# Routing of the last row tile spread over expert tiles 0 to 2, spare rows copied by two queues, only the last expert's tiles counted downwards

### What is the reference?

```python
x = x + adj @ (layernorm(x) * gnn_W)                # x: 3327 x 256, adj: 3327 x 3327
n = layernorm(x)
gate = n @ Wg + bg                                  # 8 experts
w, idx = softmax(top_k(gate, 2)), top_k index
h = relu(n @ W1[e] + b1[e])                         # 256 -> 1024
y = h @ W2[e] + b2[e]                               # 1024 -> 256
x = x + sum over the two chosen e of w[e] * y[e]
```

### What was edited?

`gate` of the last row tile stands in the middle of `up(1)`, its `rank` between the two halves of `down(0)`, its `passed` after two of the eight chunks of `up(2)`. VectorE does `choose` and `mark` before `hidden(1)` and `positions` after it. ScalarE's `gate_in` moves to between two halves of `hidden_hi(0)`. Four of the eight copies of spare rows are issued by SyncE, four by ScalarE. The tables count the tiles of experts 0 to 6 upwards, those of the last expert downwards, with four more operations.

```diff
@@ -276,9 +276,8 @@
         differs = pool_w[:, 1340:1340 + TILES]
         zneed = pool_w[:, 1380:1380 + TILES].bitcast(i32)
         code = pool_w[:, 1984:1985 + TILES].bitcast(i32)
-        start_e, end_e = pool_w[:, 256:256 + E], pool_w[:, 288:288 + E]
-        ends = pool_w[:, 960:960 + TILES]
-        in_next, moved = pool_w[:, 813:813 + E], pool_w[:, 788:788 + E]
+        turned, short = (pool_w[:, 896 + 64 * i:896 + 64 * i + TILES] for i in range(2))
+        in_pair, counts_all, apart = pool_w[:, 788:789], pool_w[:, 256:257 + E], pool_w[:, 288:288 + E]
         padat = pool_w[:, 470:470 + E].bitcast(i32)
         sexp, ssum, srec, wn, wt = (
             pool_w[:, 1800 + 4 * n:1804 + 4 * n].rearrange("p (s h) -> p s h", s=2) for n in range(5))
@@ -429,7 +428,7 @@
                 def all_there():
 
                     sp.wait_ge(pads_known, 1)
-                    pad(sp, range(E))
+                    pad(sp, range(E // 2))
                     sp.wait_ge(pad_st, 16 * E)
                     for s in range(2):
                         sp.wait_ge(sent[s], 32 * PAIRS)
@@ -538,8 +537,8 @@
                     src = wst[:, u % 2, :] if u < KD else wst[:, u % 2, :].rearrange("p (c d) -> p c d", c=4)
                     nc.scalar.activation(dst, src, ACT.Copy).then_inc(w_hi, 1)
 
-                def hidden_hi(t, s):
-                    for a in range(KB):
+                def hidden_hi(t, s, chunks=range(KB)):
+                    for a in chunks:
                         act.wait_ge(h32_rdy, KB * t + a + 1)
                         need(act, y_done, NH * (t - 1))
                         nc.scalar.activation(hsp[:, s, 0, 2 * a:2 * a + 2, :], h32[:, a, :, :], ACT.Relu) \
@@ -563,6 +562,9 @@
                     if there(t - 1):
                         with have(t - 1) as u:
                             weigh(u, 1 - s, q + s - 1)
+                    if isinstance(t, int) and t == 1:
+                        act.wait_ge(pads_known, 1)
+                        pad(act, range(E // 2, E))
                     with have(t + 1) as u:
                         exps(u, 1 - s, q + s)
                         hidden_hi(u, 1 - s)
@@ -571,8 +573,9 @@
                 root(NT - 1, 1)
                 split_row(NT - 1, 1, PAIRS - 1)
                 exps(0, 0, 0)
-                hidden_hi(0, 0)
+                hidden_hi(0, 0, range(KB // 2))
                 gate_in(NT - 1)
+                hidden_hi(0, 0, range(KB // 2, KB))
                 tiles(act, tile)
 
             @block.gpsimd
@@ -733,7 +736,8 @@
                 nc.vector.memset(one_e[:, :], 1.0).then_inc(tstep, 1)
                 nc.vector.memset(taken[:, E:E + 1], 0.0).then_inc(tstep, 1)
                 nc.vector.memset(code[:, TILES:TILES + 1], 0).then_inc(tstep, 1)
-                steps[0] = 5
+                nc.vector.memset(counts_all[:, E:E + 1], 0.0).then_inc(tstep, 1)
+                steps[0] = 6
 
             def early_tables(dve, part):
 
@@ -783,17 +787,24 @@
                                                   over(thr[:, :], (P, E, KT), "p (z k) -> p z k"), ALU.is_gt))
                 step(dve, nc.vector.tensor_reduce(in_all, counts, axis=AX.X, op=ALU.add))
                 step(dve, nc.vector.tensor_tensor(filled[:, :], in_all, taken[:, 0:E], ALU.subtract))
-                step(dve, nc.vector.tensor_tensor(moved, in_next, taken[:, 0:E], ALU.subtract))
+                step(dve, nc.vector.scalar_tensor_tensor(in_pair, in_all[:, E - 1:E], -1.0, taken[:, E - 1:E], ALU.add,
+                                                         ALU.add))
+                step(dve, nc.vector.tensor_tensor(in_all, in_all, taken[:, 1:E + 1], ALU.subtract))
                 step(dve, nc.vector.tensor_tensor_scan(cum[:, :], one_e[:, :], filled[:, :], 0.0, ALU.mult,
                                                        ALU.add))
 
                 step(dve, nc.vector.tensor_tensor(ge, over(at, (P, rest, E), "p (t z) -> p t z"),
                                                   over(cum[:, :], (P, rest, E), "p (z e) -> p z e"), ALU.is_ge))
                 step(dve, nc.vector.tensor_reduce(raw, ge, axis=AX.X, op=ALU.add))
-                step(dve, nc.vector.tensor_tensor(gw, ge, over(moved, (P, rest, E), "p (z e) -> p z e"), ALU.mult))
+                step(dve, nc.vector.tensor_tensor(gw, ge, over(in_all, (P, rest, E), "p (z e) -> p z e"), ALU.mult))
                 step(dve, nc.vector.tensor_reduce(start, gw, axis=AX.X, op=ALU.add))
-                step(dve, nc.vector.scalar_tensor_tensor(start, start, in_all[:, 0:1], at, ALU.add, ALU.subtract))
-                step(dve, nc.vector.tensor_scalar(base, raw, float(CAP), -float(S), ALU.mult, ALU.add))
+                step(dve, nc.vector.scalar_tensor_tensor(start, at, taken[:, 0:1], start, ALU.add, ALU.subtract))
+
+                step(dve, nc.vector.tensor_scalar(turned[:, 0:rest], start, -2.0, in_pair, ALU.mult, ALU.add))
+                step(dve, nc.vector.scalar_tensor_tensor(turned[:, 0:rest], raw, float(E - 1), turned[:, 0:rest],
+                                                         ALU.is_equal, ALU.mult))
+                step(dve, nc.vector.tensor_tensor(start, start, turned[:, 0:rest], ALU.add))
+                step(dve, nc.vector.tensor_scalar(base, raw, float(CAP), None, ALU.mult))
                 step(dve, nc.vector.scalar_tensor_tensor(base_i[:, EARLY:TILES], start, float(S), base, ALU.mult,
                                                          ALU.add))
                 step(dve, nc.vector.tensor_scalar(e_f[:, EARLY:TILES], raw, float(E - 1), None, ALU.min))
@@ -802,17 +813,16 @@
 
 
 
-                step(dve, nc.vector.tensor_tensor(start_e, cum[:, :], filled[:, :], ALU.subtract))
-                step(dve, nc.vector.scalar_tensor_tensor(end_e, in_all, float(S), total[:, :], ALU.mult,
+                step(dve, nc.vector.tensor_copy(counts_all[:, 0:E], total[:, :]))
+                step(dve, nc.vector.tensor_tensor(apart, counts_all[:, 1:E + 1], counts_all[:, 0:E], ALU.subtract))
+                step(dve, nc.vector.tensor_tensor(gw, ge, over(apart, (P, rest, E), "p (z e) -> p z e"), ALU.mult))
+                step(dve, nc.vector.tensor_reduce(short[:, 0:rest], gw, axis=AX.X, op=ALU.add))
+                step(dve, nc.vector.scalar_tensor_tensor(short[:, 0:rest], start, float(S), short[:, 0:rest], ALU.mult,
                                                          ALU.subtract))
-                step(dve, nc.vector.scalar_tensor_tensor(end_e, end_e, float(P), start_e, ALU.is_ge, ALU.add))
-                step(dve, nc.vector.tensor_tensor(gw, over(at, (P, rest, E), "p (t z) -> p t z"),
-                                                  over(end_e, (P, rest, E), "p (z e) -> p z e"), ALU.is_lt))
-                step(dve, nc.vector.tensor_reduce(ends[:, 0:rest], gw, axis=AX.X, op=ALU.add))
-                step(dve, nc.vector.tensor_scalar(base, e_f[:, EARLY:TILES], float(1 + E), float(E - E * E), ALU.mult,
-                                                  ALU.add))
-                step(dve, nc.vector.scalar_tensor_tensor(code[:, EARLY:TILES], ends[:, 0:rest], float(E), base,
-                                                         ALU.mult, ALU.add))
+                step(dve, nc.vector.tensor_scalar(short[:, 0:rest], short[:, 0:rest], total[:, 0:1], -float(P),
+                                                  ALU.subtract, ALU.is_ge))
+                step(dve, nc.vector.scalar_tensor_tensor(code[:, EARLY:TILES], short[:, 0:rest], float(E),
+                                                         e_f[:, EARLY:TILES], ALU.mult, ALU.add))
 
                 step(dve, nc.vector.tensor_tensor(differs[:, 1:TILES], e_f[:, 1:TILES], e_f[:, 0:TILES - 1],
                                                   ALU.not_equal))
@@ -1022,7 +1032,6 @@
                         with have(t - 1) as u:
                             result(u, 1 - s, q + s - 1)
                     if isinstance(t, int) and t == 1:
-                        positions(NT - 1, 1)
                         dve.wait_ge(total_done, 1)
                         nc.vector.tensor_copy(padat[:, :], next_ps).then_inc(pads_known, 1)
                         nc.vector.tensor_tensor(total[:, :], next_ps, region[:, :], ALU.subtract) \
@@ -1031,12 +1040,14 @@
                         slot_tables(dve)
                     with have(t) as u:
                         weights(u, s)
+                    if isinstance(t, int) and t == 0:
+                        choose(NT - 1, 1, PAIRS - 1)
+                        mark(NT - 1, 1)
                     with have(t + 1) as u:
                         hidden(u, 1 - s)
                         which(u, 1 - s)
                     if isinstance(t, int) and t == 0:
-                        choose(NT - 1, 1, PAIRS - 1)
-                        mark(NT - 1, 1)
+                        positions(NT - 1, 1)
 
                 pairs(dve, body)
                 choose(NT - 2, 0, PAIRS - 1)
```

(42 more changed lines are left out.)

### Where does the old version spend its time?

One profiled execution on the slowest core, in us unless ns is written; L12 is line 12 of the kernel. 1 busy time (PEld: TensorE's weight loads), 2 busy tenths in 40 slices (PEclk: granted clock), 3 DMA queues, 4 the chain that ended last, 5 costly groups with the idle time before them and its releaser, 6 DMA issues.

```text
span 664.6 us, 18781 instructions
## 1 busy us (share of the span) xinstructions
PE 626.5 (94%) x5314; PEld 519.6 (78%) x5315; DVE 444.9 (67%) x1262; ACT 308.6 (46%) x562; POOL 289.0 (43%) x301
## 2 busy tenths in 40 slices
PE   1699999999999999999997989999999999999994
PEld 1588999999999999999985757776777777677772
DVE  5756566576665765757778776776776767786771
ACT  3757677676776743343341333333342333333331
POOL 3665655655556523122133434344443344344343
PEclk9899999999999999999997999999999999999998
DMA  8579778887877746456236545353443354344332
GB/s 284 164 262 337 258 269 305 272 291 241 294 277 266 279 170 224 172 178 203 72 69 154 110 66 71 53 77 60 65 74 62 57 79 69 58 75 73 56 55 32
DMA packets 84205, 103.54 MB, mean 156 GB/s; under 512 B 46093, under 2 KB 76363, under 8 KB 80843
## 3 DMA queue, kind: packets, MB, share of 16 engines
q1 hardware_dynamic: 71962, 85.78, 41.9%
q0 software_dynamic: 12064, 17.18, 14.4%
q10 hardware_dynamic: 144, 0.13, 0.1%
HBM read 74.36 MB, written 22.71 MB: 146 GB/s over the span
## 4 chain that ended last, share of the span: by engine, by line
PE 86%; DVE 4%; DMA 4%; issue 2%; ACT 2%; POOL 1%; SPq 0%; DVEq 0%; POOLq 0%
PE acc L1081 30%; PE tp L1185 23%; PE acc L1200 14%; PE tp L1066 10%; PE acc L1202 7%; DMA adj_in<-in_adj_dram 2%; PE small L1102 1%; DMA w2s<-in_x_dram 1%; DVE wst L835 1%; PE small L1093 1%; DVE hid L989 1%; ACT w2s L473 1%; DMA out_dram<-adj_in,zi 1%; DVE adj_in L982 1%; POOL x_rows L625 0%
## 5 line engine op out<-in xcount | busy, mean ns | idle before, releaser
L1081 PE MATMUL acc<-hid,adjT 128*128 128x256 f16 x2028 | 248.9, 274 | 0.0
L1081 PEld LDWEIGHTS acc<-hid,adjT 128*128 128x128 f16 x2028 | 197.8, 99 | 22.0
L870 DVE SCALAR_TENSOR_TENSOR adjT<-tp,adjT 128x640 f16<-128x640 f32 (+1 forms) x156 | 114.3, 733 | 78.1 <-ACT adjT L494 74.2
L1185 PE MATMUL tp<-adj_in,w1s 128*128 128x256 f16 (+1 forms) x1488 | 163.7, 267 | 2.5 <-issue 2.5
L1185 PEld LDWEIGHTS tp<-adj_in,w1s 128*128 x1488 | 139.3, 98 | 26.1 <-issue 4.3
L1200 PE MATMUL acc<-w2s,hid 128*128 x456 | 149.9, 379 | 4.0 <-issue 4.0
L695 POOL DMA_INDIRECT out_dram<-adj_in,zi x62 | 98.0, 1580 | 97.9 <-ACT adj_in L559 79.1
L494 ACT ACTIVATE adjT<-tp 128x640 f16<-128x640 f32 (+1 forms) x156 | 98.2, 630 | 79.7 <-PE tp L1066 79.1
L1202 PE MATMUL acc<-w2s,hid 128*128 x456 | 124.3, 273 | 0.0
L1066 PE MATMUL tp<-ident,adj_in 128*128 128x128 f32 x676 | 101.4, 277 | 20.0 <-DMA adj_in<-in_adj_dram 11.5
L545 ACT ACTIVATE hid<-adj_in 128x512 f16<-128x512 f32 x124 | 76.1, 628 | 82.5 <-DVE adj_in L982 81.0
(11 more groups left out here) (140 smaller groups left out, 421.9 us busy)
## 6 DMA issues: line engine op xcount, KB each, us to landing
adj_in<-in_adj_dram SPq DMA_DIRECT2D x24, 1663.5 KB, 9.0
wst<-in_L_ffn_W_dram SPq DMA_DIRECT2D x32, 512.0 KB, 4.3
adj_in<-in_L_ffn_b_dram SPq DMA_DIRECT2D x31, 128.0 KB, 3.5
out_dram<-xin SPq DMA_DIRECT2D x26, 128.0 KB, 3.0
xin<-in_x_dram SPq DMA_DIRECT2D x25, 128.0 KB, 2.3
x_rows<-x_rows SPq DMA_DIRECT2D x8, 260.0 KB
x_rows<-w1s POOLq DMA_DIRECT2D x7, 260.0 KB, 5.4
adj_in<-in_adj_dram SPq DMA_DIRECT2D x1, 1455.6 KB, 8.8
```

What stands on the lines that cost most here:

```text
L870: nc.vector.scalar_tensor_tensor(adjT[:, g % NBUF, 1, 0:nb * P], tp[g % 2][:, 0:nb * P], S_ADJ, adjT[:, g % NBUF, 0, 0:nb * P], ALU.mult, ...
L1081: last = nc.tensor.matmul(acc[s][:, 0, :], adjT[:, g % NBUF, av, b * P:(b + 1) * P], hid[:, blk, hv, :], start=(blk == 0 and n == 0), stop ...
L1185: last = nc.tensor.matmul(h_ps[c // 2][:, c % 2, slots], w, xT[:, s, xv, k, slots], start=(k == 0 and n == 0), stop=(k == KD - 1 and n == 2))
```

### How long did it take before?

| what | value |
|---|---|
| median of 3 runs | 663.4 us (663.09 to 664.82) |
| profiled execution, its time | 666.35 us |
| profiled execution, its span | 664.6 us |
| TensorE busy | 626.5 us (94%) |
| VectorE busy | 444.9 us (67%) |
| ScalarE busy | 308.6 us (46%) |
| GpSimd busy | 289.0 us (43%) |
| mean granted clock of TensorE | 0.988 |

### Faster or slower?

Change in run time: -0.58%.

| | before | changed |
|---|---|---|
| median, 5 runs each | 664.14 us (663.09 to 664.98) | 660.78 us (660.43 to 661.02) |
| ratio, changed to before | | 0.9942, 95% interval 0.9931 to 0.9953 |
| profiled execution: time, span | 666.35, 664.6 us | 660.58, 658.8 us |

The ratio is a gain of 0.58%, or 3.9 us of 664.1; the medians differ by 3.4 us.

The account below looks back on a forecast made before the run. TensorE bounds the expert stage, except where the last row tile is routed. Gains of 6.0 us less 0.9, 0.6 and 0.5 gave 4.0 us, so 659.4 us, with a range of 656.7 to 662.2.

Parts of the forecast that it names:

- The idle stretch goes: Between down(0) and up(2): gate, rank and passed have answers when TensorE reaches them, so up(2) begins about 3.3 us earlier.
- The clock gives back 2.7 us: In up(2): with no idle stretch ahead it keeps the full clock, worth 7.96 less 5.24, or 2.7 us.
- VectorE makes TensorE wait 0.9 us for tile 2's hidden values: At up(3): hidden(2) stays near 364 behind VectorE's tables, so TensorE comes about 0.9 us too early.
- The load of tile 4 costs 0 to 1.5 us, taken as 0.6, and the next two loads 0.5: Ahead of up(4): load issued perhaps 2 us earlier, 0 to 1.5 us waiting left; loads 5 and 6 may cost another half.
- The 2.85 us stall stays, and the order of the tiles is neutral: In down(4): stall of 2.85 us left in, though it may move; numbers of full and half tiles and the tail stay.

### Why the forecast held, and which terms missed

The forecast was 659.4 us within 656.7 to 662.2, a gain of 4.0 us. The changed kernel took 660.78 us, and the ratio of 0.9942 is a gain of 3.9 us.

**The main cause** is that TensorE no longer stands idle while the last row tile is routed. In the profiled execution of before, its busy time fell to 0.66 of 4 us ahead of the first matmuls of tile 2, and the following 4 us ran at half clock. 28 matmuls without use put into that stretch, with nothing moved, gave 2.7 us (ratio 0.9959); empty instructions in the same place gave nothing (1.0016). So most of the gain of 3.9 us is to be had by keeping TensorE busy, without starting anything earlier. What the filled kernel gained is not the clock alone: its profiled execution also lacks a later stall of 2.85 us that before has, of which more below. The new tables add nothing to that beyond the noise (0.9965 with both, 0.9959 with the matmuls alone), which fits that matmuls and tables each do away with that stall.

**The idle stretch goes: right.** The forecast was that tile 2 would start 3.3 us earlier, straight behind tile 0. It starts 3.85 us earlier, measured from the start of tile 0 (16.40 us after it in place of 20.25), and each answer of VectorE is there when TensorE asks.

**The clock gives back 2.7 us: right as a mechanism, mis-sized.** In the profiled execution of before, tile 2's 48 matmuls took 7.96 us, of the changed kernel 5.4, so 2.5 us there; the forecast took a 5.24 of the chain of waits from a 7.96 of the timeline, where the timeline has 5.40. But the kernel with the new tables alone had 3.37 us in the same place between TensorE's last matmul of tile 0 and the first of tile 2, against 3.73 before, and its profiled execution kept a granted clock of 1.00. With the stretch filled as well, the ratio went from 0.9982 to 0.9965, a gain of 1.1 us, with intervals that overlap. On one chip 23 executions of before spread from 661.57 to 666.94 us, the three fastest being those with the highest mean clock, and 12 of the new tables with the stretch filled from 661.65 to 662.93 us. One profiled execution had been taken for all. That also fits the narrow runs of the changed kernel, 660.43 to 661.02 us where before had 663.09 to 664.98, and that the spans fell by 5.8 us and the times by 3.4. Of the lower clock the Trainium skill, page "TensorE: Matmul & The Clock Gate", section "What's actually happening", says that a hardware monitor lets the array have half its clock pulses after it was idle. The trace of before agrees: 0.50 is half of full speed, 1.2 in place of 2.4 GHz, after an idle stretch. The same section says that the monitor's window does not start with the kernel but runs free; that would let one execution lose the clock and the next not, and the profiles show both outcomes (0.50 before and with empty instructions, 1.00 with the new tables alone). But no run sets that phase, and the stretch that kept the clock was also 0.36 us the shorter, so which of the two decided is open.

**VectorE makes TensorE wait 0.9 us for tile 2's hidden values: right in kind, 1.60 us in size.** With the tables of before, four operations fewer, and the routing moved, that wait is 0.16 us; with the new tables and all copies on one queue it is 1.59 us. The difference of 1.4 us is the new tables', where 0.9 us had been allowed for the whole wait.

**The load of tile 4 costs 0 to 1.5 us, taken as 0.6, and the next two loads 0.5: they cost nothing.** The issue of tile 4's load came only 0.8 us earlier, at 370.91, not 2 us, and still early enough; behind it TensorE waits for no load in the changed kernel. With all copies on one queue, tile 4 waits 0.55 us, and the kernel takes 0.9946 of before, the same within the intervals. In the kernel with the routing moved alone, TensorE comes 1.4 us earlier, as the tables are shorter, and there the same load is a wait of 2.53 us. That wait, and the 1.78 us that are left there of the stall in tile 4, go a long way to explain why this part alone gained only 2.0 us, though it starts tile 2 earlier by 3.85 us and keeps the clock. VectorE's tables and the spare copies end almost together; to shorten one uncovers the other.

**The 2.85 us stall stays, and the order of the tiles is neutral: this step failed.** The forecast kept the stall, and said that the order leaves the number of full and half tiles as it was and the end of the kernel too. The number did stay, the places did not. Tile 4 was a half tile, and the stall lay in its second product; now tile 4 is full and the stall is gone. The new tables alone gave 1.2 us (ratio 0.9982), part of which may be the 0.36 us by which tile 2 starts earlier with them, and on top of the moved routing 1.6 us (0.9946 against 0.9970, all copies on one queue in both). Near the end the same order costs something: half tiles 26 and 27 are neighbours, and TensorE pauses 0.36, 0.56, 0.64 and 1.00 us where before it paused 0.36 and 0.55, which is 1.7 us more; with the new tables alone the four pauses are 0.39, 0.56, 0.59 and 1.01 us. Some of it is won back at other half tiles: the changed kernel is 6.2 us ahead of before when tile 7 starts, and 5.5 us at the last matmul.

What the stall is: in the trace of before, TensorE stops at 394.56, a 16 KB packet of an instruction queue runs from 395.11 to 396.04, and TensorE goes on at 397.41. The Trainium skill, page "Runtime: NRT & Kernel Launch", section "Instruction fetch mechanics", says that a branch to code outside the loaded pages forces a fetch before the engine can go on. The trace is in keeping with that, as a half tile takes the other branch of the product. The size goes with the packet in all three kernels that stall: where it began 0.55 us after TensorE had stopped (before) the gap was 2.85 us, 0.38 us after (empty instructions, which shift all later code by 56) 2.58 us, and 0.64 us ahead (routing moved) 1.78 us, and each time TensorE went on 1.3 to 1.5 us after the packet's end. With the stretch filled the packet that corresponds ran from 389.12 to 390.08, over before TensorE came to that product, and there was no gap; in all four, tile 4 is a half tile. A first half tile alone does not bring the stall: in the changed kernel it is tile 5, and the pauses around it are 0.31 us at most. What sets the time of the packet is open, and that it is TensorE's is argued from this timing only.

**The sum.** The parts add up as ratios: routing moved 0.30%, tables 0.24% on top, second queue 0.04%, together 0.58%; the last is inside the noise. Cut the other way, the filled stretch together with the new tables gives 0.35%, and the earlier start of tile 2, with the second queue, only the 0.23% that are left, or 1.5 us of its 3.85; the traces have the same 1.5 us (the last matmul at 312.86 and 314.33 us after the start of tile 0), but the intervals of these two ratios overlap. That 4.0 us came out so close to 3.9 is in part luck. The clock term was too large, by up to 1.6 us over many executions, and VectorE's wait too small by 0.7. Against that the start came some 0.5 us earlier than forecast, the loads did not cost their 1.1, and the new tables, given no gain in the forecast, brought 1.2 to 1.6.

### What carries over to other kernels?

A pause of a busy TensorE costs more than its length where the next matmuls run at the lower clock, and it need not cost that in every execution: look at the spread of the runs and their clocks, and price it by filling the pause with matmuls that nobody reads before moving real work. When work is moved so that an engine arrives earlier, ask which of the next inputs is ready by then; here VectorE's tables took 1.60 us back, and with shorter tables the load of tile 4 took 2.53 us. By the ratios only some 1.5 us of a head start of 3.85 us were left. The order of uneven tiles is a term of its own: where short tiles stand decides what they meet, and two in a row outrun the engine behind.

### What was not expected of the hardware?

- An idle stretch of 3.73 and 3.77 us with three matmuls of 8 columns in it was followed by a granted clock of 0.50 in the profiled executions of before and of the kernel with empty instructions (the 48 matmuls behind it took 7.96 and 7.87 us), and one of 3.37 us by 1.00 in that of the new tables alone (5.41 us).
- A stall of TensorE at its first half tile was 2.85, 2.58, 1.78 us or none, according to when one 16 KB instruction packet of 0.92 to 0.96 us ran; it ended 1.3 to 1.5 us after that packet.
- Issuing eight 260 KB copies from two queues in place of one ended the issues 5.6 us earlier, counted from the start of tile 0 (at 31.6 and 26.0 us), but brought the load that waits for the copies forward by 1.4 us only (35.98 to 34.59).
